# The mixing of a tile one tile later in TensorE's order, in the eight attentions of a four-layer decoder

## The chip, the cores and the metric

The kernel runs on one core of one Trainium2 chip. The metric is the device time of one execution in microseconds (us), as the median of several runs. A core has five engines that run unsynchronized and wait for each other by semaphores: TensorE (PE in the profile, its weight loads PEld), VectorE (DVE), ScalarE (ACT), GpSimd (POOL) and SyncE (SP).

## The reference, cut to what matters

A decoder of four layers on x of (16, 64, 128), with a source ctx of the same shape. Each layer is a self attention, a cross attention and a feed-forward block, each on the normalized stream and added to it. Eight of these steps are a softmax attention with 16 heads of 8 features over 64 keys:

```python
q, k, v = (h @ Wq + bq), (m @ Wk + bk), (m @ Wv + bv)        # 16 heads of 8
attn = softmax(einsum("bqhd,bkhd->bhqk", q, k) * scale + bias)
x = x + einsum("bhqk,bkhd->bqhd", attn, v).reshape(B, T, D) @ Wo + bo
```

They differ in what is added to the scores. Three have nothing (layer 0 self, layer 2 cross, layer 3 cross). Layer 0 cross adds a relative-position table ("rel"), layer 1 self and the attention in layer 1's feed-forward block a mask ("strict", "causal"). Layer 1 cross holds two, one over the source with a mask of keys ("src") and one over the target with a table ("tgt"). The other blocks (expert layers, an LSTM, a delta-rule network, a quantized feed-forward) are not touched by the change.

## The kernel before, in words

The 1024 tokens lie as 8 tiles of 128 rows; a tile holds two sequences of 64. The weights and the residual stream X stay in on-chip memory. The kernel is a chain of phases, and each phase is a block with one instruction list per engine. A phase begins when all engines have ended the one before. Inside a phase nothing but semaphores orders the engines: each works through its own list in order, and an instruction that waits holds up all that stand behind it on its engine.

An attention is one phase, the function `attend`. The work on tile t passes through these steps:

- POOL `mask_keys(t)`: keys of the tile spread over the head groups.
- PE `scores(t)`: first the added term, if there is one (L734, L737 or L745), then 16 matmuls (L757), into banks 0 to 3.
- DVE `shift(t)`: the maximum over keys (L815), then scores minus maximum (L816), which signals `subbed`. Banks 0 to 3 exist once, so `scores(t+1)` waits for `subbed` of tile t.
- ACT `exponent(t)`: exp (L861), signals `exped`.
- PE `turn_probs(t)`: 8 transposes (L770) in two halves, signal `turned`.
- ACT `copy_probs(t)`: two copies (L855), one for each half, into the buffer `PT[t % 2]`, signal `copied`.
- PE `mix(t)`: 32 matmuls of probabilities with values (L783) into bank 6, signals `mixed`. It waits for `copied` of its tile and for `normed` of the tile before.
- DVE `normalize_mix(t)`: reciprocal of the sums (L823; with "strict" one more step, L825), then the product (L828), signals `normed`.
- PE `turn_out(t)`: one transpose (L793) into bank 7. It waits for `normed` of t and for `added` of tile t-1.
- ACT `copy_out(t)`: copy (L870, or L872 with a bias), signals `ocopied`.
- PE `project_out(t)`: the output projection (L799) into bank 7, signals `projected`.
- DVE `add(t)`: the sum with the residual (L835), signals `added`; then the statistics of tile t-1 for the next normalization (L842).

The order on each engine is written out by hand with `stages`. It runs over steps 0, 1, 2, ...; in each step it goes through a list of pairs (stage, lag) and emits the stage for tile step - lag, if there is such a tile. The lists before are

```python
PE:  stages((scores, 0), (turn_out, 2), (turn_probs, 1), (project_out, 2), (mix, 1))
DVE: stages((shift, 0), (add, 2), (normalize_mix, 1))
ACT: stages((exponent, 0), (copy_out, 1), (copy_probs, 0))
```

`busy(pe, bank, n)` emits n idle products: matmuls of 512 columns (L293) whose result nobody reads. They stand after `scores(0)` (8), before `turn_out` of the last tile (3), before its `project_out` (1) and behind that (3).

Of the kernel before, what the change touches and what calls it, by code (L numbers as in the profile page):

```python
# [27 lines left out]
TILES = TOK // P  # L28
# [121 lines left out]
def decoder_kernel(nc, d, out, first=0, last=12):  # L150
# [19 lines left out]
    with ctx:  # L170
# [120 lines left out]
        def busy(pe, bank, n):  # L291
            for _ in range(n):
                pe.matmul(PS[:, bank, :].rearrange("p (r k) -> p r k", r=4), onesb[:, :],  # L293
                          identb[:, :].unsqueeze(1).broadcast_to([P, 4, P]), start=True, stop=True)
# [395 lines left out]
        def attend(wo, dst, bias=None, bias_row=None, value_bias=None, fresh=False, load=None, root=True, behind=None):  # L690
# [3 lines left out]

            LAST = TILES + 2
            with phase("masked", "scored", "vec", "subbed", "exped", "turned", "copied", "mixed", "normed",
                       "oturned", "ocopied", "projected", "added", "based", "behind") as (block, s):
                four = lambda a: a.rearrange("p (g r k) -> p g r k", g=4, r=4)  # L700
# [2 lines left out]
                def stages(*order):  # L703

                    for step in range(LAST):
                        for stage, lag in order:
# [20 lines left out]
                @block.tensor  # L727
                def _(pe):
                    def add_bias(t, g):

                        o = PS[:, g, 0:256].rearrange("p (r k) -> p r k", r=4)
                        if bias in ("causal", "strict"):
                            m = (causalb if bias == "causal" else strictb)[:, :]
                            pe.matmul(o, identb[:, :], m.unsqueeze(1).broadcast_to([P, 4, SEQ]), start=True, stop=False)  # L734
                        elif bias == "src":
                            rows = slice(32 * g, 32 * g + PER)
                            pe.matmul(o, cst("two")[rows, :], SRC[rows, t, :].unsqueeze(1).broadcast_to([PER, 4, SEQ]),  # L737
                                      start=True, stop=False)
                        elif bias is not None:
                            for i in range(4):  # L740
                                rows = slice(32 * i, 32 * i + 32)
                                to = slice(32 * ((i + g) % 4), 32 * ((i + g) % 4) + 32)
                                a = REL[rows, g, :, :] if bias == "rel" else \
                                    w("c_tgt_odd" if g % 2 else "c_tgt_even")[rows, :].unsqueeze(1).broadcast_to([32, 4, SEQ])
                                pe.matmul(o[to], ident[rows, rows], a, start=True, stop=False)  # L745

                    def scores(t):
                        if t > 0:
                            pe.wait_ge(s["masked"], t)
                            pe.wait_ge(s["subbed"], t)  # L750
                        for g in range(4):
                            add_bias(t, g)
                        for b in range(PER):
                            q = slice(b * SEQ, (b + 1) * SEQ)
                            for g in range(4):
                                rows = slice(32 * g, 32 * g + 32)
                                mm = pe.matmul(PS[q, g, 0:256].rearrange("p (r k) -> p r k", r=4),  # L757
                                               QT[rows, t * P + b * SEQ:t * P + (b + 1) * SEQ], KM[t][rows, :, q],
                                               start=bias is None, stop=True)
                        mm.then_inc(s["scored"], 1)  # L760
                        if t == 0:
                            busy(pe, 7, 8)

                    def turn_probs(t):
                        pe.wait_ge(s["exped"], t + 1)
                        for half in range(2):
                            if t > 0:
                                pe.wait_ge(s["copied"], 2 * t - 1 + half)
                            for j in range(4 * half, 4 * half + 4):
                                mm = pe.transpose(PS[:, 4 + half, (j % 4) * P:(j % 4 + 1) * P],  # L770
                                                  EX[t % 3][:, j * P:(j + 1) * P], ident)
                            mm.then_inc(s["turned"], 1)

                    def mix(t):

                        if t > 0:
                            pe.wait_ge(s["normed"], t)
                        for half in range(2):
                            pe.wait_ge(s["copied"], 2 * t + 1 + half)
                            for j in range(4 * half, 4 * half + 4):  # L780
                                for b in range(PER):
                                    q = slice(b * SEQ, (b + 1) * SEQ)
                                    mm = pe.matmul(mixed[q, 2 * j:2 * j + 2, :], PT[t % 2][:, j, q],  # L783
                                                   VD[:, PER * t + b, j, :, :], start=True, stop=True)
                        mm.then_inc(s["mixed"], 1)

                    def turn_out(t):
                        if t == TILES - 1:
                            busy(pe, 0, 3)
                        pe.wait_ge(s["normed"], t + 1)  # L790
                        if t > 0:
                            pe.wait_ge(s["added"], t)
                        pe.transpose(PS[:, 7, P:2 * P], ON[t % 2], ident).then_inc(s["oturned"], 1)  # L793

                    def project_out(t):
                        if t == TILES - 1:
                            busy(pe, 0, 1)
                        pe.wait_ge(s["ocopied"], t + 1)
                        pe.matmul(PS[:, 7, 0:P], OT[t % 2], wo, start=True, stop=True).then_inc(s["projected"], 1)  # L799
                        if t == TILES - 1:  # L800
                            busy(pe, 0, 3)

                    stages((scores, 0), (turn_out, 2), (turn_probs, 1), (project_out, 2), (mix, 1))

                @block.vector
                def _(dve):
                    c = Chain(dve, s["vec"])

                    def shift(t):
                        S = PS[:, 0:4, 0:256].rearrange("p g (r k) -> p g r k", r=4)  # L810
                        dve.wait_ge(s["scored"], t + 1)
                        if t > 2:
                            dve.wait_ge(s["turned"], 2 * (t - 2))
                        m = MX[t % 2].rearrange("p (g r) -> p g r", g=4)
                        c.step(dve.tensor_reduce(m, S, AX.X, ALU.max))  # L815
                        dve.tensor_tensor(four(EX[t % 3]), S, m.unsqueeze(3).broadcast_to([P, 4, 4, SEQ]), ALU.subtract)\  # L816
                            .then_inc(s["subbed"], 1)

                    def normalize_mix(t):

                        r = RI[t % 2]
                        dve.wait_ge(s["mixed"], t + 1)
                        c.step(dve.reciprocal(r, mixed[:, :, HD]))  # L823
                        if bias == "strict":
                            c.step(dve.tensor_scalar(r, r, cst("notfirst"), None, ALU.mult))  # L825
                        if t > 1:
                            dve.wait_ge(s["oturned"], t - 1)
                        dve.tensor_tensor(ON[t % 2].rearrange("p (h e) -> p h e", e=HD), mixed[:, :, 0:HD],  # L828
                                          r.unsqueeze(2).broadcast_to([P, HEADS, HD]), ALU.mult).then_inc(s["normed"], 1)

                    def add(t):
                        if t == 0 and bias_row is not None:
                            dve.wait_ge(s["based"], 1)
                        dve.wait_ge(s["projected"], t + 1)
                        dve.tensor_tensor(dst[:, t, :], dst[:, t, :], PS[:, 7, 0:P], ALU.add).then_inc(s["added"], 1)  # L835
                        if t > 0:
                            count(t - 1)

                    def count(t):

                        dve.wait_ge(s["added"], t + 1)
                        c.mark(dve.bn_stats(stats[:, t, :], dst[:, t, :]))  # L842

                    stages((shift, 0), (add, 2), (normalize_mix, 1))
                    count(TILES - 1)
                    c.join()

                @block.scalar
                def _(act):
# [22 lines left out]
                            ins = act.activation(OT[t % 2], PS[:, 7, P:2 * P], ACT.Identity, bias=value_bias)  # L872
                        ins.then_inc(s["ocopied"], 1)

                    stages((exponent, 0), (copy_out, 1), (copy_probs, 0))

        def lstm_scales(pool, sem):
            gates = lambda a: a.rearrange("p (q g u) -> p q g u", q=4, g=4)
# [1726 lines left out]
```

## Time and profile before

| | |
|---|---|
| median of 3 runs | 1422.39 us (1406.78, 1422.39, 1424.89) |
| profiled execution, its own time | 1408.83 us |
| its span, first to last instruction | 1407.0 us |
| TensorE busy | 1122.9 us (80%) |
| VectorE busy | 758.2 us (54%) |
| ScalarE busy | 541.6 us (38%) |
| GpSimd busy | 297.4 us (21%) |
| mean granted TensorE clock | 0.938 of full speed |

The span leaves 1.83 us of the profiled execution's own time outside. The profiled execution stands with the fastest of the three runs, about 14 us under the median. Start times in the rows below count from the start of the span. The eight attentions lie at about 42 to 76 us (no added term), 83 to 124 ("rel"), 281 to 319 ("strict"), 328 to 367 ("src"), 375 to 415 ("tgt"), 602 to 640 ("causal"), 766 to 800 and 1312 to 1346 us (no added term).

### The profile page before, as it was taken

What the parts mean: (1) busy time and instruction counts of PE and PEld (TensorE: products, weight loads), DVE (VectorE), ACT (ScalarE), POOL (GpSimd) and SP (SyncE); (2) the same over time, 40 slices, a digit from 0 to 9 for tenths busy, and PEclk for the clock granted to TensorE, in tenths of its full rate; (3) what the DMA queues carried; (4) which work ended last, traced back from release to release, by engine and by line L of the source; (5) the groups of instructions that cost most, each with busy time, mean ns of one, the idle gap of its engine ahead of it and who ended that gap; (6) DMA issues with size and microseconds to landing.
All of it is one profiled execution on the core that took longest, in us unless ns stands there. A gap on an engine that the chain in (4) does not pass through costs nothing. (4 is left out here: it accounts for less than half of the span.)

```text
span 1407.0 us, 33221 instructions
## 1 busy us (share of the span) xinstructions
PE 1122.9 (80%) x13976; PEld 743.2 (53%) x13976; DVE 758.2 (54%) x2078; ACT 541.6 (38%) x966; POOL 297.4 (21%) x278
## 2 busy tenths in 40 slices
PE   5888999888887777883668966847999999987863
PEld 3555444365564443562544623734777777775532
DVE  6756233486555443564035773334466666673867
ACT  3555222254342223252323501214555554533552
POOL 1220000022200000022322004442444444430300
PEclk9999999999999998996789987979999999999996
DMA  5400777000000000004210024221000000000000
GB/s 215 144 2 32 179 192 190 15 2 2 2 2 2 2 2 1 1 2 148 57 51 2 23 80 136 53 57 68 3 2 3 2 2 3 2 3 0 2 1 15
DMA packets 31268, 59.84 MB, mean 43 GB/s; under 512 B 4456, under 2 KB 19432, under 8 KB 30768
## 3 DMA queue, kind: packets, MB, share of 16 engines
q1 hardware_dynamic: 25872, 46.52, 11.4%
q10 hardware_dynamic: 2688, 6.70, 1.3%
q0 software_dynamic: 2560, 4.49, 1.0%
q8 instruction: 111, 1.82, 0.5%
q14 instruction: 37, 0.30, 0.1%
HBM read 52.42 MB, written 9.77 MB: 44 GB/s over the span
## 5 line engine op out<-in xcount | busy, mean ns | idle before, releaser
L293 PE MATMUL PS<-identb,onesb 128*128 128x512 bf16 x519 | 146.0, 418 | 104.0 <-PEq L166 43.1
L433 POOL TENSOR_TENSOR BIG<-KT,CS 128x512 f32<-128x512 f32 x64 | 65.9, 1059 | 455.8 <-DVE KT L546 214.6
L293 PEld LDWEIGHTS PS<-identb,onesb 128*128 128x128 bf16 x519 | 50.3, 107 | 169.5 <-issue 72.2
L815 DVE TENSOR_REDUCE BIG<-PS 128x16 f32<-128x1024 f32 x64 | 78.4, 1225 | 55.6 <-PE PS L757 53.8
L861 ACT ACTIVATE BIG<-BIG 128x1024 f32<-128x1024 f32 x64 | 67.7, 1057 | 61.3 <-DVE BIG L816 61.3
L1574 DVE TENSOR_TENSOR BIG<-BIG 128x1024 f32<-128x1024 f32 x32 | 39.2, 1226 | 78.9 <-ACT BIG L1566 66.6
L783 PE MATMUL PS<-VD,BIG 128*64 128x18 f32 x2048 | 71.4, 212 | 11.9 <-ACT BIG L855 10.9
L816 DVE TENSOR_TENSOR BIG<-PS,BIG 128x1024 f32<-128x1024 f32 x64 | 78.4, 1224 | 2.2
L783 PEld LDWEIGHTS PS<-VD,BIG 128*64 128x64 f32 x2048 | 66.7, 138 | 22.8 <-issue 18.9
L855 ACT ACTIVATE BIG<-PS 128x512 f32<-128x512 f32 x128 | 69.5, 594 | 19.7 <-PE PS L770 18.3
L770 PE MATMUL PS<-CS,BIG 128*128 128x128 f32 x512 | 68.1, 276 | 0.9 <-ACT BIG L861 0.9
L1566 ACT ACTIVATE BIG<-PS 128x1024 f32<-128x1024 f32 x32 | 32.8, 1024 | 80.6 <-PE PS L1544 80.6
L1868 PE MATMUL PS<-BIG,HT 128*128 128x512 f32 x128 | 59.1, 615 | 3.5 <-ACT BIG L2019 3.5
L1527 PE MATMUL PS<-BIG 128*128 128x512 f32 x128 | 60.4, 594 | 1.9 <-DVE BIG L1574 1.9
L1544 PE MATMUL PS<-HT,BIG 128*128 128x512 f32 x128 | 60.0, 592 | 0.0
L770 PEld LDWEIGHTS PS<-CS,BIG 128*128 128x128 f32 x512 | 56.5, 141 | 5.8 <-ACT BIG L861 4.2
L1648 PE MATMUL PS<-WT,BIG 128*16 128x128 f32 x504 | 26.8, 286 | 34.3 <-DVE BIG L1694 33.8
L1887 PE MATMUL PS<-BIG,EXTRA 64*64 64x64 f32 x1280 | 47.0, 219 | 4.0 <-POOL EXTRA L2123 4.0
L2019 ACT ACTIVATE BIG<-PS 128x512 f32<-128x512 f32 x64 | 37.8, 598 | 31.2 <-PE PS L1868 31.2
L757 PE MATMUL PS<-BIG,QT 32*64 32x256 f32 x1024 | 44.6, 399 | 3.6 <-DVE BIG L816 2.7
L1198 PE MATMUL PS<-KT,BIG 128*128 128x160 f32 (+1 forms) x192 | 36.4, 332 | 11.5 <-issue 5.0
L1683 DVE SCALAR_TENSOR_TENSOR BIG<-BIG 128x64 f32<-128x64 f32 x64 | 17.9, 279 | 50.1 <-ACT BIG L1667 50.1
(452 smaller groups left out, 2363.1 us busy)
## 6 DMA issues: line engine op xcount, KB each, us to landing
BIG<-gates_dram SPq DMA_DIRECT2D x64, 256.0 KB, 4.3
BIG<-L2f_w_dram SPq DMA_DIRECT2D x48, 128.0 KB, 2.8
WT<-weights_dram ACTq DMA_DIRECT2D x1, 4685.5 KB
BIG<-L0f_w_dram SPq DMA_DIRECT2D x16, 256.0 KB, 3.4
BIG<-L1f_w_dram SPq DMA_DIRECT2D x16, 256.0 KB, 5.8
BIG<-L3a_w_dram SPq DMA_DIRECT2D x1, 2048.0 KB, 8.0
xs_dram<-slots_dram SPq DMA_DIRECT2D x1, 1300.0 KB, 13.3
EXTRA<-xs_dram SPq DMA_DIRECT2D x15, 81.2 KB, 2.1
```

Source lines behind the costliest of these rows:

```text
L293: pe.matmul(PS[:, bank, :].rearrange("p (r k) -> p r k", r=4), onesb[:, :], identb[:, :].unsqueeze(1).broadcast_to([P, 4, P]), start=True, ...
L433: return pool.tensor_tensor(KM[t], KT[:, t * P:(t + 1) * P].unsqueeze(1).broadcast_to([P, GROUPS, P]), cst("gmask").unsqueeze(2).broadcast ...
L770: mm = pe.transpose(PS[:, 4 + half, (j % 4) * P:(j % 4 + 1) * P], EX[t % 3][:, j * P:(j + 1) * P], ident)
L783: mm = pe.matmul(mixed[q, 2 * j:2 * j + 2, :], PT[t % 2][:, j, q], VD[:, PER * t + b, j, :, :], start=True, stop=True)
L815: c.step(dve.tensor_reduce(m, S, AX.X, ALU.max))
L816: dve.tensor_tensor(four(EX[t % 3]), S, m.unsqueeze(3).broadcast_to([P, 4, 4, SEQ]), ALU.subtract)\
L855: act.activation(PT[t % 2][:, 4 * half:4 * half + 4, :], PS[:, 4 + half, :].rearrange("p (j q) -> p j q", j=4), ACT.Copy)\
L861: act.activation(EX[t % 3], EX[t % 3], ACT.Exp).then_inc(s["exped"], 1)
L1527: pe.matmul(PS[:, 6 + h, :], W2[u][:, c * P:(c + 1) * P], HID[c % 2][:, h * HALF:(h + 1) * HALF], start=False, stop=False, skip_group_chec ...
L1544: mm = pe.matmul(PS[:, 2 * (c % 2) + h, :], W1[unit % 2][:, c * P:(c + 1) * P], HT[:, h * HALF:(h + 1) * HALF], start=True, stop=True)
L1868: pe.matmul(PS[:, project_bank[t], :], HT[:, t * P:(t + 1) * P], W4[:, bass.ts(h, HALF)], start=True, stop=True).then_inc(s["projected"], 1)
L1887: mm = pe.matmul(place(bank, rows, t), blocks(left)[rows, t, :], blocks(right)[rows, t, :], start=True, stop=True)
```

## The change

TensorE's order within a step becomes `scores` of tile t, `turn_out` of t-3, `mix` of t-2, `turn_probs` of t-1, `project_out` of t-3. So the mixing, the output transpose and the projection of a tile all come one step later, and the mixing stands ahead of the turning of the next tile's probabilities. VectorE normalizes the mix of t-2 and then adds t-3, in that order; ScalarE's `copy_out` comes one step later. Each attention has one step more (`LAST`). The idle products at the very end of each attention go from 3 to 1. In the attention over the source alone, 4 idle products are added behind `scores(0)`, 2 ahead of `scores(2)` and 2 ahead of `mix(0)`.

```diff
-            LAST = TILES + 2
+            LAST = TILES + 3
...
                     def scores(t):
+                        if t == 2 and bias == "src":
+                            busy(pe, 7, 2)
                         if t > 0:
                             pe.wait_ge(s["masked"], t)
                             pe.wait_ge(s["subbed"], t)
...
                         if t == 0:
-                            busy(pe, 7, 8)
+                            busy(pe, 7, 12 if bias == "src" else 8)
...
                         if t > 0:
                             pe.wait_ge(s["normed"], t)
+                        elif bias == "src":
+                            busy(pe, 7, 2)
                         for half in range(2):
                             pe.wait_ge(s["copied"], 2 * t + 1 + half)
...
                         if t == TILES - 1:
-                            busy(pe, 0, 3)
-
-                    stages((scores, 0), (turn_out, 2), (turn_probs, 1), (project_out, 2), (mix, 1))
+                            busy(pe, 0, 1)
+
+                    stages((scores, 0), (turn_out, 3), (mix, 2), (turn_probs, 1), (project_out, 3))
...
-                    stages((shift, 0), (add, 2), (normalize_mix, 1))
+                    stages((shift, 0), (normalize_mix, 2), (add, 3))
...
-                    stages((exponent, 0), (copy_out, 1), (copy_probs, 0))
+                    stages((exponent, 0), (copy_out, 2), (copy_probs, 0))
```

## Rows read from the trace of the kernel before

**Rows 1.** Timeline, VectorE: start us, us, instruction; first and last L815 of attentions, one third.

```profile
42.91 1.23 DVE L815 TENSOR_REDUCE BIG<-PS 128x16 f32<-128x1024 f32 x1 [5.09 <-PE PS L757]
...
67.46 1.23 DVE L815 TENSOR_REDUCE BIG<-PS 128x16 f32<-128x1024 f32 x1
...
766.69 1.23 DVE L815 TENSOR_REDUCE BIG<-PS 128x16 f32<-128x1024 f32 x1 [1.71 <-PE PS L757]
...
773.52 1.23 DVE L815 TENSOR_REDUCE BIG<-PS 128x16 f32<-128x1024 f32 x1
...
1312.34 1.23 DVE L815 TENSOR_REDUCE BIG<-PS 128x16 f32<-128x1024 f32 x1 [1.65 <-PE PS L757]
...
1336.57 1.23 DVE L815 TENSOR_REDUCE BIG<-PS 128x16 f32<-128x1024 f32 x1
```

**Rows 2.** Timeline, all engines, one tile in the middle of an attention without added term.

```profile
786.66 0.69 PE L757 MATMUL PS<-BIG,QT 32*64 32x256 f32 x16
...
787.06 0.29 DVE L828 TENSOR_TENSOR BIG<-PS,BIG 128x128 f32<-128x128 f32 x1
787.40 0.14 PEld L793 LDWEIGHTS PS<-CS,BIG 128*128 128x128 f32 x1 [0.51 <-DVE BIG L828]
...
787.60 1.09 PE L770 MATMUL PS<-CS,BIG 128*128 128x128 f32 x8
...
788.35 1.08 ACT L855 ACTIVATE BIG<-PS 128x512 f32<-128x512 f32 x2 [0.30 <-PE PS L770]
...
788.71 1.23 DVE L816 TENSOR_TENSOR BIG<-PS,BIG 128x1024 f32<-128x1024 f32 x1
...
789.09 1.11 PE L783 MATMUL PS<-VD,BIG 128*64 128x18 f32 x32 [0.18 <-ACT BIG L855]
...
790.13 0.69 PE L757 MATMUL PS<-BIG,QT 32*64 32x256 f32 x16
790.25 0.24 DVE L823 RECIPROCAL BIG<-PS 128x16 f32<-128x16 f32 x1
...
790.93 1.22 DVE L815 TENSOR_REDUCE BIG<-PS 128x16 f32<-128x1024 f32 x1
```

**Rows 3.** Timeline, all engines, one tile of the attention over the source.

```profile
355.74 1.23 DVE L816 TENSOR_TENSOR BIG<-PS,BIG 128x1024 f32<-128x1024 f32 x1
...
357.11 0.71 PE L737 MATMUL PS<-SRC,CS 2*128 2x256 f32 x8
...
358.55 1.22 DVE L815 TENSOR_REDUCE BIG<-PS 128x16 f32<-128x1024 f32 x1 [0.70 <-PE PS L757]
```

**Rows 4.** Timeline, all engines, end of the attention of rows 2, from the last L816.

```profile
792.18 1.22 DVE L816 TENSOR_TENSOR BIG<-PS,BIG 128x1024 f32<-128x1024 f32 x1
...
793.33 0.28 DVE L835 TENSOR_TENSOR X<-X,PS 128x128 f32<-128x128 f32 x1
...
794.55 1.09 PE L770 MATMUL PS<-CS,BIG 128*128 128x128 f32 x8
...
795.48 0.39 PE L799 MATMUL PS<-WT,BIG 128*128 128x128 f32 x2
795.91 0.29 DVE L835 TENSOR_TENSOR X<-X,PS 128x128 f32<-128x128 f32 x1 [1.59 <-PE PS L799]
...
796.05 1.11 PE L783 MATMUL PS<-VD,BIG 128*64 128x18 f32 x32 [0.18 <-ACT BIG L855]
...
797.84 0.33 PE L793 MATMUL PS<-CS,BIG 128*128 128x128 f32 x1
```

**Rows 5.** Timeline, TensorE, first tiles of the attention over the source.

```profile
329.89 1.90 PE L293 MATMUL PS<-identb,onesb 128*128 128x512 bf16 x8
...
332.69 0.71 PE L737 MATMUL PS<-SRC,CS 2*128 2x256 f32 x8 [0.91 <-DVE BIG L816]
```

**Rows 6.** Stretches: from:to, length, PE busy (instructions), granted clock, DMA share, GB/s.

```profile
45.35:48.77 3.42, 2.67 (x54) 1.00 1.12 415
...
427.64:431.06 3.42, 2.05 (x41) 1.00 0.00 0
431.06:434.47 3.41, 3.41 (x40) 0.50 0.02 5
```

## The prediction

> **What bounds the kernel now.** TensorE is busy for 80% of the span, so the first thought is that its time is what counts. But the change moves work inside the eight attentions and takes none away, so what matters is which wait ends last there. I read, in this order: the granted clock over time (every one of the eight attentions ran at the full level), then the starts of L815, the first VectorE step of a tile, as the beat of each attention, then all engines' timeline over one tile and over the end of an attention.
>
> The beat. In the three attentions without added term L815 repeats every 3.42 us in the first tiles (766.69 to 773.52, two tiles in 6.83 [rows 1]) and every 3.48 us later (from 790.93 [rows 2] and the first L815 at 766.69 [rows 1] the seven intervals sum to 24.24). With an added term the beat is 4.07, as in the attention over the source.
>
> Two loops compete for it. **Loop A** runs through banks 0 to 3, which exist once: L815, then L816, whose end releases the scores of the next tile, whose end releases L815. Without added term: L816 at 788.71 ends at 789.94, scores at 790.13, L815 at 790.93 [rows 2]. With one: L816 at 355.74 ends at 356.97, the added term at 357.11, L815 at 358.55 [rows 3]; the release takes 0.14 there against 0.19 without. **Loop B** is the one that the change cuts: L828 at 787.06, turn_out at 787.40 (its load sat idle for it), transposes 787.60, copies 788.35, mixing 789.09, reciprocal 790.25, which is 3.19, and 0.28 more to the next L828 [rows 2], 3.47 in all. So without added term loop B (and the mixing that the scores queue behind) sets 3.48 where loop A alone would give the 3.42 of the first tiles. With an added term loop A is the longer one by itself, since the term stands in loop A and TensorE starts it right after L816.
>
> **The change part by part.**
>
> *The loops.* With the mixing a tile later all that TensorE waits for between two scores was made in the step before, so loop B is gone. Without added term the beat falls to loop A's 3.42; seven intervals take 23.94. Saved: 24.55 - 23.94 = 0.61 in layer 0's (67.46 less 42.91), 24.24 - 23.94 = 0.30 in layer 2's, and 24.23 - 23.94 = 0.29 in layer 3's [rows 1, 2]. **1.2 us** in all. In the five with an added term nothing: loop A stays as it is. What is next: TensorE's own work in a step, scores to turn_out 0.74, turn_out 0.20, transposes 0.93, projection and mixing together about 1.35 (788.52 to the next scores, less the wait for the copies), some 3.2 [rows 2], and VectorE's list, some 3.3 by my estimate (two long steps of 1.2 each [rows 2] and four short ones at 0.2 to 0.3). Both fit under 3.42, with little to spare.
>
> *The ramp.* The first mixing leaves step 1, where it ran while VectorE held the scores back, so it costs nothing there and finds room in step 2. Eight idle products take 1.90, so the 4 added ones at most 0.95: they would end at 332.74 instead of 331.79, and the next TensorE work starts at 332.69, released by VectorE [rows 5]; 0.05 at most. The two pairs stand in steps 2 where TensorE waits for VectorE anyway: nothing.
>
> *The end of an attention.* Here I find the cost. Take layer 2's, from the last L816 at 792.18 [rows 4].
> 1. Before, the last transposes start at 794.55 [rows 4], as soon as exp is done. In the new order `turn_out` of tile 5 and `mix` of tile 6 stand ahead of them, and `turn_out(5)` waits for `added` of tile 4. VectorE comes to that add late: it now stands behind `normalize_mix(5)`. VectorE takes up what follows L816 at 793.33 [rows 4]; plus 0.28 to L828 [rows 2], plus 0.20 for the issue of the add and 0.29 for it: 794.10. turn_out at 794.16, mixing some 0.19 behind it (787.40 to 787.60 [rows 2]) at 794.35, and its 1.04 (789.09 to 790.13 [rows 2]) leaves the transposes at 795.39. That is **0.84 later**. ScalarE's exp, 0.3 later too because the copies of tile 6 come later, is hidden in it.
> 2. Transposes to projection 0.93 and projection to add 0.43 (794.55, 795.48, 795.91 [rows 4]): `add(5)` at 796.75, done at 797.04. `turn_out(6)` waits for it (797.10), and `mix(7)` stands behind `turn_out(6)`: 797.29, though its copies would let it start at 795.39 + 1.50 = 796.89 (794.55 to 796.05). Before it started at 796.05 [rows 4]. Now **1.24 later**.
> 3. Mixing to reciprocal 1.16 [rows 2], the reciprocal at 798.45, L828 at 798.73; `add(6)` is behind it on VectorE, at 798.93, done at 799.22. `turn_out(7)` waits for that and for the three idle products, which now stand behind `project_out(6)`: 799.28 against 797.84 [rows 4]. **1.44 later**, and all behind it moves along unchanged (copy, projection, add, two statistics).
>
> The three idle products at the very end become one; they end before VectorE's last statistics, so this gives nothing. The same chain of waits stands in all eight attentions; in the one over the source the last tiles have the same form, and with "strict" one more small VectorE step stands in it, which I leave out. Eight times 1.44 is **11.5 us**. The lower bound of this term is nothing, if what is delayed would have waited anyway, and the upper is the whole length of a late mixing and the two adds, about 2 us each: 16.
>
> By one rule of the Trainium skill (TensorE: Matmul & The Clock Gate, "The mechanism") TensorE's window lets a weight load be pulled ahead of matmuls still in flight if it does not conflict with them. In this trace the load of L793 starts only with the wait's end, after 0.51 us idle [rows 2]; were it pulled ahead of waits, each of the two delayed mixings would start some 0.14 earlier, and the sum would be 2.2 us less. The row decides: I take nothing off.
>
> *Clock.* The ramp is emptier now. In a stretch like 45.35 to 48.77 TensorE was busy 2.67 [rows 6]; without the mixing (1.11 [rows 2]) about 1.6 to 1.8 stay. Elsewhere the granted clock fell to the lower level (1.2 of 2.4 GHz) after a stretch with 2.05 busy [rows 6], so a fall in some ramps can't be excluded. No row shows an attention at the lower level. Its price is bounded by nothing, where waits cover it, and by half the 3.2 of a tile's TensorE work for a stretch of 3.41: about 1.6 us for each. I take nothing and keep both ends for the range.
>
> **Sum.** -1.2 + 11.5 = +10.3 us against the profiled 1408.8: 1419.1. The four executions of before stand in two groups, 1406.8 and 1408.8, and 1422.4 and 1424.9; I have no row that tells why, and the changed kernel will likely show both. I add the sum to their mean, 1415.7: **1426**, a slowdown of 0.7%. A measurement of this kernel tells about 2% (28 us) from no change, so my forecast is "within 2%".
>
> **The rivals.**
> 1. *The end costs nothing and only the loops gain.* For it: exp and the copies are 0.3 late by themselves, and VectorE might come to the adds earlier than I reckon. Against it: the waits of `turn_out` on `added` are in the code and each link has its row. It gives -1.2: 1414.5.
> 2. *TensorE's list becomes the bound of the loops.* Work of 3.2 plus two waits of some 0.1 is close to 3.42; then the beat stays at 3.48 and 1.2 is not saved: 1427.2. It costs little either way.
> 3. *The clock falls in every ramp* (the side slower than before). Scores and transposes alone fill step 1. Eight stretches of 1.6 are 12.8: 1439. It decides the sign beyond 2% only from (28.4 - 10.3)/8 = 2.3 us for each attention, that is from more than one low stretch in each; with two, 1452.
> 4. *The gain reaches all eight.* If the starts of scores with an added term were held by TensorE's order rather than by L816, those beats could fall from 4.07 to TensorE's own 3.2 plus about 0.65 for the term: 0.2 in 35 intervals, -7; with rival 1's end it gives 1407.5, the one case on the faster side. Against it: that work starts 0.14 after L816's end [rows 3].
> 5. *The change doesn't do what it says*: the added idle products in one ramp change no granted clock, as it was full there already. Likely, and worth nothing in either case.
>
> **How the numbers follow.** Forecast with loops saved or not (rival 2 differs by 1.2 us) 0.72; rival 1 0.12; rival 3 0.10, of which 0.04 beyond 2%; rival 4 0.06, of which 0.01 to 0.02 beyond 2% if other parts move too. The sum with its unknown terms runs from +4 (half the cost at the ends) to +15; laid over the two groups, 1407.8 and 1423.6, it spans 1412 to 1439. Rival 1 in the lower group reaches 1407. I give 1408 to 1440. Faster by over 2%: 0.02. Within 2%: 0.94. Slower by over 2%: 0.04.
>
> **What would show it in the profile after.** L815 every 3.42 us in the three plain attentions and still 4.07 over the source. From the last L816 to the last L793 7.05 us instead of 5.66 [rows 4]; idle time of L793 and of the mixing put down to L835, not L828; the last L783 no longer released by ScalarE's copy. The granted clock at the full level in the ramps. I would be wrong if VectorE reaches `add(4)` before L816's end, or if transposes of the last tile still follow exp at once, or if the clock falls in the ramps, which would show as L815 intervals above 3.5 in tiles 1 to 3.

## The result, and the profile after

The changed kernel takes 1442.87 us (median of 10 runs, 1439.75 to 1447.64) against 1409.4 us before (10 runs, 1404.35 to 1424.89): a ratio of 1.021, 95% interval 1.0166 to 1.0254. It is slower by 33.5 us in the medians. The interval lies on both sides of the 2% that divides "same" from "slower", so that it is slower is clear, and that it is slower by more than 2% is not. All ratios with an interval, here and below, leave out runs that took over 1.5% longer than the fastest of their kernel, and they need not be the quotient of the medians. The profiled execution took 1443.4 us, with a span of 1441.5 against 1407.0, so 34.5 us are to be found.

The page of the changed kernel, total busy time and the granted clock over 40 slices, and last the same line of clock from the page of the kernel before:

```profile
PE 1144.8 (79%) x13968; PEld 759.8 (53%) x13968; DVE 758.6 (53%) x2078; ACT 535.1 (37%) x966; POOL 296.5 (21%) x278
...
PEclk8999999997599999999598999987999999999996
...
PEclk9999999999999998996789987979999999999996
```

TensorE works 22 us longer with eight instructions fewer. The tenth and the eleventh slice, at 324 to 396 us, are at 7 and 5 tenths (9 stands for 90% or more): that is the attention over the source, which ran at the full level before.

Now the beat, as before from the starts of the first VectorE step (here L819; the lines are four lower). VectorE's timeline, start us, us, in a plain attention after (layer 2), the lines that answer to [rows 2]:

```profile
820.41 1.22 DVE L819 TENSOR_REDUCE BIG<-PS 128x16 f32<-128x1024 f32 x1
821.67 1.22 DVE L820 TENSOR_TENSOR BIG<-PS,BIG 128x1024 f32<-128x1024 f32 x1
822.81 0.25 DVE L827 RECIPROCAL BIG<-PS 128x16 f32<-128x16 f32 x1
...
823.49 0.29 DVE L846 BATCH_NORM_STATS2 stats<-X 128x6 f32<-128x128 f32 x1
823.82 1.23 DVE L819 TENSOR_REDUCE BIG<-PS 128x16 f32<-128x1024 f32 x1
```

The beat is 3.41 where [rows 2] had 3.48: loop B is gone, and VectorE's short steps fit between two shifts. Seven intervals take 23.90 in layer 2 and in layer 3, and 24.05 in layer 0 (one interval of 3.56). That is 1.2 us in all, as reckoned.

The same view over the source, TensorE's part of it and the first steps of VectorE:

```profile
336.62 1.23 DVE L819 TENSOR_REDUCE BIG<-PS 128x16 f32<-128x1024 f32 x1 [2.31 <-PE PS L759]
340.69 1.22 DVE L819 TENSOR_REDUCE BIG<-PS 128x16 f32<-128x1024 f32 x1 [1.58 <-PE PS L759]
344.76 1.23 DVE L819 TENSOR_REDUCE BIG<-PS 128x16 f32<-128x1024 f32 x1 [1.59 <-PE PS L759]
351.62 1.22 DVE L819 TENSOR_REDUCE BIG<-PS 128x16 f32<-128x1024 f32 x1 [3.63 <-PE PS L759]
...
343.32 0.71 PE L737 MATMUL PS<-SRC,CS 2*128 2x256 f32 x8 [1.28 <-DVE BIG L820]
344.58 0.94 PE L293 MATMUL PS<-identb,onesb 128*128 128x512 bf16 x2
345.45 1.90 PE L787 MATMUL PS<-VD,BIG 128*64 128x18 f32 x32
347.29 1.97 PE L772 MATMUL PS<-CS,BIG 128*128 128x128 f32 x8
```

Two beats of 4.07, then 6.86 and 6.82 until the end; the mixing that took 1.11 [rows 2] takes 1.90. The stretches show why (from:to, length, PE busy, granted clock, DMA share, GB/s; the columns of the other engines stand between):

```profile
313.90:317.40 3.50, 2.36 (x43) 2.05 (x42) 2.02 (x9) 2.14 (x4) 0.00 (x0) 1.00 0.00 0
317.40:320.80 3.40, 2.93 (x35) 2.44 (x35) 0.78 (x3) 2.54 (x4) 0.00 (x0) 0.50 0.01 2
...
341.30:344.70 3.40, 2.12 (x30) 0.92 (x29) 1.84 (x2) 2.05 (x3) 2.56 (x3) 1.00 0.00 0
344.70:348.10 3.40, 3.40 (x38) 2.61 (x37) 3.00 (x4) 0.00 (x0) 0.00 (x0) 0.50 0.00 0
...
361.80:399.30 37.50, 35.71 (x299) 24.83 (x297) 13.45 (x31) 11.76 (x20) 0.00 (x0) 0.50 0.01 2
399.30:402.70 3.40, 3.40 (x68) 2.44 (x67) 2.56 (x3) 1.33 (x2) 1.04 (x1) 1.00 0.00 0
```

The clock fell at 344.7, behind a stretch with TensorE busy 2.12 of 3.40, in the ramp where the first mixing used to be, and came back only at 399.3, in the projections of the next step. TensorE was busy for 52.8 of these 54.6 us. It had fallen once already, at 317.4 for 6.8 us, in the end of the attention before ("strict").

Last the end of an attention, all engines, layer 2, the lines that answer to [rows 4]:

```profile
825.08 1.23 DVE L820 TENSOR_TENSOR BIG<-PS,BIG 128x1024 f32<-128x1024 f32 x1
...
826.71 0.28 DVE L839 TENSOR_TENSOR X<-X,PS 128x128 f32<-128x128 f32 x1
...
827.11 0.14 PEld L797 LDWEIGHTS PS<-CS,BIG 128*128 128x128 f32 x1 [0.99 <-DVE BIG L832]
827.14 0.30 PE L797 MATMUL PS<-CS,BIG 128*128 128x128 f32 x1 [0.83 <-DVE X L839]
...
828.41 1.09 PE L772 MATMUL PS<-CS,BIG 128*128 128x128 f32 x8
...
830.20 0.30 PE L797 MATMUL PS<-CS,BIG 128*128 128x128 f32 x1 [0.47 <-DVE X L839]
...
830.43 1.11 PE L787 MATMUL PS<-VD,BIG 128*64 128x18 f32 x32
...
832.52 0.30 PE L797 MATMUL PS<-CS,BIG 128*128 128x128 f32 x1
```

The output transpose L797 waits for the add L839, twice, with everything behind it. From the last L820: last transposes at 3.33 (before 2.37), last mixing at 5.35 (3.87), last output transpose at 7.44 (5.66).

From the starts of the first and last L819 and of the last statistics in each attention, in us against before:

| attention | seven beats | end | of the end: at the lower clock |
|---|---|---|---|
| layer 0 self | -0.50 | +1.75 | |
| layer 0 cross, "rel" | 0.0 | +1.76 | |
| layer 1 self, "strict" | 0.0 | +4.10 | 2.3 |
| layer 1 over the source | +13.8 | +7.57 | 5.8 |
| layer 1 over the target | 0.0 | +1.76 | |
| layer 1, "causal" | 0.0 | +1.75 | |
| layer 2 cross | -0.34 | +1.75 | |
| layer 3 cross | -0.33 | +1.75 | |

The way from the attention over the source to the next takes 1.7 longer too (still low at first). So: loops -1.2, eight ends of 1.75 are 14.0, and the lower clock 13.8 + 5.8 + 1.7 + 2.3 = 23.6. That is 36.4; the stretches between the attentions, where the clock also changes from run to run, give 1.9 back.

### The profile page after: what moved, and what is told of

Same layout as the page of the kernel before. It is cut to its first block and busy times, and to the rows that moved or that the text cites. A ratio compares the mean times of both kernels' runs of the same rounds, so it can differ in the third digit from the quotient of the medians.

```text
span 1441.5 us, 33205 instructions
## 1 busy us (share of the span) xinstructions
PE 1144.8 (79%) x13968; PEld 759.8 (53%) x13968; DVE 758.6 (53%) x2078; ACT 535.1 (37%) x966; POOL 296.5 (21%) x278
## 5 line engine op out<-in xcount | busy, mean ns | idle before, releaser
L819 DVE TENSOR_REDUCE BIG<-PS 128x16 f32<-128x1024 f32 x64 | 78.4, 1225 | 69.7 <-PE PS L759 69.4
L820 DVE TENSOR_TENSOR BIG<-PS,BIG 128x1024 f32<-128x1024 f32 x64 | 78.4, 1224 | 2.2
L787 PE MATMUL PS<-VD,BIG 128*64 128x18 f32 x2048 | 78.6, 221 | 0.1
L787 PEld LDWEIGHTS PS<-VD,BIG 128*64 128x64 f32 x2048 | 72.0, 150 | 11.3 <-issue 5.5
L772 PE MATMUL PS<-CS,BIG 128*128 128x128 f32 x512 | 76.3, 296 | 0.9 <-ACT BIG L865 0.9
L772 PEld LDWEIGHTS PS<-CS,BIG 128*128 128x128 f32 x512 | 60.0, 150 | 5.9 <-ACT BIG L865 4.2
L1652 PE MATMUL PS<-WT,BIG 128*16 128x128 f32 x504 | 26.4, 282 | 36.6 <-DVE BIG L1698 36.4
L1891 PEld LDWEIGHTS PS<-BIG,EXTRA 64*64 64x64 f32 x1280 | 42.0, 135 | 5.1 <-POOL EXTRA L2127 5.1
```

The source lines that it names most:

```text
L1891: mm = pe.matmul(place(bank, rows, t), blocks(left)[rows, t, :], blocks(right)[rows, t, :], start=True, stop=True)
```

## The experiments

Each kernel ran beside the kernel before on the same chip. Changed kernel here: 1.021 of before, 1442.87 us. The diffs are against the changed kernel unless the text says otherwise. An end is counted in this section up to the start of the last but one statistics, 0.20 us less than in the table above: 10.09 in a plain attention of the changed kernel, 8.34 before.

**The order without the idle products.** All edits of the idle products undone.

```diff
-                        if t == 2 and bias == "src":
-                            busy(pe, 7, 2)
...
-                            busy(pe, 7, 12 if bias == "src" else 8)
+                            busy(pe, 7, 8)
...
-                        elif bias == "src":
-                            busy(pe, 7, 2)
...
-                            busy(pe, 0, 1)
+                            busy(pe, 0, 3)
```

> The changed kernel with its new order alone: the idle products as before (8 behind the first scores, none added in the attention over the source, 3 at the end of each attention). Theory 1 (the emptier ramp lets the granted clock fall, and the new list can't raise it again): the clock falls in the attention over the source here too, its beat is 6.8 us instead of 4.07, and the whole kernel takes 1436 to 1448 us. Theory 2 (the added idle products move the work so that the clock falls): the clock stays full there, the beat is 4.07, and only the longer ends remain: some 8 x 1.75 - 1.2 = 13 us over the kernel before, 1418 to 1424.

1446.7 us (4 runs), ratio 1.0247 (1.0176 to 1.0319). The order alone makes the whole loss; theory 2 falls. Its stretches, same columns, first in the ramp of layer 0's self attention, then in "strict", then over the source:

```profile
46.70:50.10 3.40, 2.09 (x52) 1.71 (x53) 2.43 (x3) 1.72 (x3) 3.40 (x5) 1.00 0.80 294
50.10:63.80 13.70, 13.54 (x141) 9.94 (x138) 8.22 (x14) 6.83 (x11) 0.81 (x1) 0.50 0.42 137
63.80:67.20 3.40, 3.21 (x67) 2.54 (x59) 3.14 (x6) 1.75 (x5) 0.00 (x0) 1.00 0.00 0
...
295.90:299.30 3.40, 1.68 (x27) 0.86 (x26) 2.02 (x2) 2.14 (x3) 3.40 (x4) 1.00 0.00 0
299.30:309.50 10.20, 10.20 (x106) 8.47 (x105) 6.28 (x10) 3.37 (x6) 0.55 (x1) 0.50 0.01 2
...
357.30:401.70 44.40, 43.43 (x417) 32.04 (x414) 18.89 (x38) 15.22 (x26) 0.00 (x0) 0.50 0.00 1
```

Five of the eight ramps fell in this execution. In four the clock came back after 3.4 to 13.7 us, and their seven beats took 0.8 to 4.8 us more than in the changed kernel. Only over the source did it stay low to the end.

**The idle products without the order.** The same edits made to the kernel before.

> The kernel before with the changed idle products alone (12 instead of 8, 2 and 2 in the ramp of the attention over the source; 1 instead of 3 at each end) and the old order. Theory 1: no attention falls to the lower level, beats of 4.07 and 3.48, the time within 0.5% of before. Theory 2: the idle products themselves bring the fall, 20 us more. If the shorter tail of idle products matters, phases behind the attentions lose a stretch at the lower level, 1 to 2 us each.

1408.42 us (10 runs), ratio 0.9986 (0.9949 to 1.0022). No attention falls. The one trace of the added products is a beat of 4.30 instead of 4.07 over the source. They cost 0.2 us there, and the shorter tail costs nothing that can be seen.

**The old order over the source alone.** The diff is against the kernel before.

```diff
+            old = bias == "src"
...
+                    if old:
+                        stages((scores, 0), (turn_out, 2), (turn_probs, 1), (project_out, 2), (mix, 1))
+                    else:
+                        stages((scores, 0), (turn_out, 3), (mix, 2), (turn_probs, 1), (project_out, 3))
```

(VectorE's and ScalarE's lists and `LAST` likewise, and 8 idle products and no added ones there.)

> The changed kernel, but the attention over the source has the old order and the old idle products in its ramp; the other seven are changed. Theory 1: the whole of the beat of 6.8 goes, 13.8 us of the loop and 7 to 8 of its end and what follows, so 21 us less than the changed kernel: 1419 to 1424. A rival, that the lower level comes from what runs ahead of this attention (the late fall at the end of the one before), expects the old order to run at the lower level here as well: 1436 or more.

1426.35 us (10 runs), ratio 1.0101 (1.0059 to 1.0144), some 17 us under the changed kernel; 21 were expected. Over the source the seven beats are back at 28.49 and the end at 8.43, which is 21 us less in that attention; "strict" and "causal" fell in their ramps here and took 3.4 and 0.7 us more. The rival of the expectation isn't settled by this trace: it named the late fall at the end of "strict", and here the clock fell in the ramp of "strict" (beats of 5.62 and 5.73) and was full at its end. The order alone settles a part of it. There "strict" ended at the full clock, and so did the way to the next attention, which begins at 345.1, and over the source the clock fell all the same:

```profile
309.50:353.90 44.40, 38.12 (x545) 24.87 (x544) 28.73 (x68) 22.23 (x37) 9.06 (x9) 1.00 0.01 2
```

So the late fall is not needed for the one over the source. Whether it helps is open, as the runs with the changed kernel's own ramp show further down.

**A burst in the middle.** 16 idle products ahead of the scores of tile 4 over the source.

```diff
+                        if t == 4 and bias == "src":
+                            busy(pe, 0, 16)
```

> The changed kernel with a burst of 16 idle products ahead of the scores of tile 4 in the attention over the source. Theory 1a (two stable states: once raised, the clock stays up under the new list as it does in the other seven attentions): the clock rises during the burst (6.8 us of products at the lower level), tiles behind it run at 4.07, and the kernel is some 5 to 15 us faster than the changed one. Theory 1b (the new list with this added term can't hold the full level): it falls again within a few tiles, and the kernel is as slow or up to 7 us slower.

1429.8 us (4 runs), ratio 1.0135 (1.0066 to 1.0203). Its stretches:

```profile
341.90:345.30 3.40, 2.12 (x29) 0.82 (x28) 1.78 (x3) 1.95 (x3) 2.46 (x3) 1.00 0.00 0
345.30:359.00 13.70, 13.70 (x116) 9.37 (x115) 6.15 (x9) 4.64 (x7) 0.00 (x0) 0.50 0.00 1
359.00:362.40 3.40, 3.40 (x35) 1.33 (x32) 0.00 (x0) 0.00 (x0) 0.00 (x0) 1.00 0.00 0
362.40:389.00 26.60, 23.42 (x370) 16.91 (x364) 16.55 (x36) 11.66 (x21) 0.00 (x0) 1.00 0.01 2
```

and the burst itself in TensorE's timeline:

```profile
356.28 4.95 PE L293 MATMUL PS<-identb,onesb 128*128 128x512 bf16 x16
361.16 0.71 PE L737 MATMUL PS<-SRC,CS 2*128 2x256 f32 x8
```

The clock rises 2.7 us into the burst and stays up to the end: the beat with the burst in it takes 10.57, then come three beats of 4.07 and an end of 10.18. Theory 1a holds: the new list can hold the full level over the source, and by itself it didn't raise it here. The attention has two states with the same instructions.

**The ramp filled over the source.** 8 instead of 2 idle products ahead of `scores(2)`.

```diff
-                            busy(pe, 7, 2)
+                            busy(pe, 7, 8)
```

> The changed kernel with 8 idle products instead of 2 ahead of the scores of tile 2 in the attention over the source, where TensorE stood idle for 1.28 us. They take 1.7 us, so up to 0.4 may show in that one beat. Theory 1 (the idle ramp causes the fall of the clock): no fall there, beat 4.07 throughout, the end of this attention some 10.2 us instead of 16.0, the kernel about 20 us faster than the changed one, 1420 to 1426. Theory 2 (some later thing, as the sparse first columns of the added term, brings the fall): still low, as slow as the changed kernel.

1421.12 us (4 runs, 1414.79 to 1431.5), ratio 1.0111 (1.0031 to 1.019). TensorE in that ramp:

```profile
339.52 1.89 PE L293 MATMUL PS<-identb,onesb 128*128 128x512 bf16 x8
341.40 0.71 PE L737 MATMUL PS<-SRC,CS 2*128 2x256 f32 x8
```

No fall, seven beats of 4.07 (28.49), an end of 10.18: some 22 us come back in the medians (21 us in this execution, from the start of that attention to the next) for six idle products that end as the scores are released. "Strict" and "causal" fell for one stretch each in this execution, 0.8 us apiece.

**The waits of the ends.** Output transposes of the last three tiles into bank 2: `turned_out(t)` is that bank for them and bank 7 for the others, and ScalarE's `copy_out` reads from it.

```diff
-                        if t > 0:
+                        if t >= TILES - 3:
+                            pe.wait_ge(s["subbed"], TILES)
+                        elif t > 0:
                             pe.wait_ge(s["added"], t)
-                        pe.transpose(PS[:, 7, P:2 * P], ON[t % 2], ident).then_inc(s["oturned"], 1)
+                        pe.transpose(turned_out(t), ON[t % 2], ident).then_inc(s["oturned"], 1)
...
+                        if t >= TILES - 3:
+                            pe.wait_ge(s["added"], t)
                         pe.matmul(PS[:, 7, 0:P], OT[t % 2], wo, start=True, stop=True).then_inc(s["projected"], 1)
```

> The changed kernel, but the output transposes of the last three tiles of each attention go to bank 2, which is free once the last shift has read it, and so no longer wait for the add of the tile before (the projection does). Theory A (my chain: the waits of turn_out on the add hold up the mixing and the turning behind them): the last transposes start with the end of exp, the last mixing 1.1 us earlier, and an end takes about 9.0 instead of 10.09 us in every attention at the full clock; the kernel some 8 to 10 us faster than the changed one. Rival B (the ends are long because ScalarE's exp and copies come late): the ends stay within 0.3 of 10.09.

1432.26 us (median of all ten runs, which lie between 1413.5 and 1456.55), ratio 1.0111 (1.0058 to 1.0164) from the six fastest. The ends at the full clock take 9.21 instead of 10.09. In layer 2's, from the last shift on:

```profile
808.59 1.23 DVE L825 TENSOR_TENSOR BIG<-PS,BIG 128x1024 f32<-128x1024 f32 x1
...
811.67 1.09 PE L773 MATMUL PS<-CS,BIG 128*128 128x128 f32 x8
...
813.16 1.11 PE L788 MATMUL PS<-VD,BIG 128*64 128x18 f32 x32
...
815.18 0.27 PE L800 MATMUL PS<-CS,BIG 128*128 128x128 f32 x1
```

The last transposes come at 3.08 (3.33 with the wait, 2.37 before), the last mixing at 4.57 (5.35, 3.87), the last output transpose at 6.59 (7.44, 5.66). So half of the longer end (0.88 of 1.75) is the wait for the add, as theory A has it, and rival B falls; the other half stays, as the rows have it, since the output transpose of tile 5 now waits for `normalize_mix` (0.73 us idle put down to it) and the mixing of tile 6 still stands ahead of the last transposes. The gain in the mixing was 0.78, not 1.1. This execution also shows that the lock, a fall from which the attention doesn't come back by itself, is not the source attention's own. The attention with "rel" fell in its ramp and stayed low through all its tiles, until 4.6 us behind its last L824:

```profile
92.70:96.10 3.40, 1.72 (x58) 0.78 (x57) 1.77 (x3) 1.92 (x3) 3.38 (x4) 1.00 0.02 5
96.10:133.60 37.50, 37.50 (x495) 26.76 (x492) 19.18 (x32) 13.18 (x23) 0.00 (x0) 0.50 0.01 2
```

And over the source the clock held here (seven beats of 4.07), with a stretch in the ramp as sparse as the one behind which it fell in the changed kernel:

```profile
350.40:353.80 3.40, 2.12 (x30) 0.92 (x29) 1.85 (x2) 2.06 (x3) 2.57 (x3) 1.00 0.00 0
```

TensorE's list is the changed kernel's there up to the last three tiles. So a sparse ramp makes a fall possible and not certain. The run with the add first, below, has the same list and held there too. In both, "strict" had ended at the full clock; in the two executions of this list that fell, the changed kernel's and the burst's, it had not. These are four executions, and they don't show what decides.

**Both, with all ramps filled.** The kernel with the freed bank, with 12 idle products behind the first scores, 6 (8 over the source) ahead of `scores(2)` and 2 ahead of the first mixing in every attention.

> The kernel with the freed bank at the ends (the run before, e6_bank), and idle products in the ramps of all eight attentions: 12 behind the first scores, 6 ahead of the scores of tile 2 (8 over the source), 2 ahead of the first mixing. Theory 1 with A: no attention falls to the lower level, beats 3.42 in the plain ones and 3.95 to 4.08 in the others from the first tile, ends of 9.2; what stays over the kernel before is 8 x 0.87 - 1.2 = 5.8 us: 1412 to 1417, without runs far above. If the falls have another cause than the empty ramp, the scatter of e6_bank (1413 to 1457) stays.

1410.3 us (10 runs, 1406.02 to 1415.26) against 1403.63 us, ratio 1.0037 (1.0007 to 1.0067). In the profiled execution all eight attentions ran at a granted clock of 1.00, with beats of 3.42, 3.95, 4.07 and 4.08 and ends of 9.2 to 9.6. What stays, 5.2 us by the ratio and 6.7 by the medians, fits the 5.8 that the ends and the loops leave. The ten runs lie within 10 us where those with the freed bank alone lay within 43. As only the idle products in the ramps were added, the falls came from the emptier ramps.

**The old order in a bare ramp.** The kernel before, without the 8 idle products behind the first scores over the source.

> The kernel before without the 8 idle products behind the first scores in the attention over the source. It asks whether the old order locks at the lower level as well once the clock has fallen in the ramp. If the lock belongs to the list with this added term in any order: beats of 6 to 7 us until the end of the attention, some 20 us more than before. If it belongs to the new order alone: either no fall or a fall of one to three stretches with beats back at 4.07 behind it, 0 to 5 us more.

1413.54 us (one run). The old order falls as well, and comes back:

```profile
329.70:333.10 3.40, 0.93 (x24) 0.23 (x16) 2.33 (x2) 0.84 (x1) 3.14 (x4) 1.00 0.00 0
333.10:350.20 17.10, 16.83 (x164) 12.00 (x165) 8.16 (x12) 6.72 (x10) 4.88 (x5) 0.50 0.01 2
350.20:353.60 3.40, 3.40 (x66) 2.53 (x65) 2.18 (x6) 1.99 (x4) 0.00 (x0) 1.00 0.00 0
```

The seven beats take 34.54 (5.06, 5.99, 6.62, 4.66, then 4.07), 6 us more: a little over the 0 to 5 expected if the lock belongs to the new order, far under the 20 if it doesn't. It is one execution; it does not prove that the old order never locks. The end of "strict" fell here as well (0.50 from 312.6 to 319.5), under the old order, so the 2.3 us that the table books for it need not be the change's.

**Without the added term.** The order alone as above, and the mask of keys left out over the source: its 8 matmuls are not computed (the mask holds zeros).

> The new order with the idle products as before, and the mask of keys left out of the attention over the source (its 8 matmuls of 2 rows; the mask holds zeros). It asks whether the lower level persists because of that added term. If so: the clock falls in the ramp, perhaps, but comes back within four stretches as in the plain attentions, beats of some 5.65 while low and 3.42 behind; that attention is some 20 us shorter than with the term. If the term doesn't matter: low until its end, beats of 5.65, only 8 us shorter.

1417.67 us (one run). The clock did not fall there at all (seven beats 23.91, end 10.21), so the run can't say whether the term keeps the clock down.

**VectorE's add first.**

```diff
-                    stages((shift, 0), (normalize_mix, 2), (add, 3))
+                    stages((shift, 0), (add, 3), (normalize_mix, 2))
```

> The changed kernel with VectorE's add ahead of its normalize_mix in each step, as it was before. My chain has the first wait of the end on the add behind normalize_mix: here that link is 0.5 us shorter (last transposes 0.3 to 0.5 earlier), but normalize_mix of tile 6 stands behind the add of tile 5, which waits for its projection, so the last mixing and the last output transpose gain nothing or lose up to 0.4. Ends of 10.0 to 10.5 instead of 10.09. The loops stay at 3.42 and 4.07. The rival B (ScalarE late) expects no change in any link.

1434.78 us (one run). I was wrong here. The ends at the full clock take 11.5 to 11.8 us (12.3 in "strict"), some 1.5 more than in the changed kernel, and in the plain attentions the beat goes to 3.69. Over the source the clock held in all seven beats. VectorE then TensorE in layer 2's:

```profile
816.40 0.29 DVE L839 TENSOR_TENSOR X<-X,PS 128x128 f32<-128x128 f32 x1 [0.33 <-PE PS L803]
...
820.09 0.29 DVE L839 TENSOR_TENSOR X<-X,PS 128x128 f32<-128x128 f32 x1 [2.71 <-PE PS L803]
...
817.43 0.33 PE L797 MATMUL PS<-CS,BIG 128*128 128x128 f32 x1 [1.07 <-DVE BIG L832]
821.12 0.33 PE L797 MATMUL PS<-CS,BIG 128*128 128x128 f32 x1 [1.07 <-DVE BIG L832]
```

The add now waits for a projection that TensorE issues last in its step, `normalize_mix` stands behind it, and the next output transpose waits for that: a new loop. The change had to swap VectorE's list.

## Why the prediction came out as it did

The forecast was 1426 us, +0.7%, "within 2%"; the measurement is +2.1% and 1443 us, above the named 1440. The direction and the mechanism at the ends were right. The clock, taken at nothing, was the largest term: 23.6 us in the profiled execution, against 14.0 for the ends.

- *Loops*: right to a tenth in the sum. -1.2 reckoned, -1.2 measured; the five with an added term unchanged (two of them, "strict" and "causal", at 3.95 and not at the 4.07 that the text gives all five).
- *Ends*: the right chain, 1.44 reckoned and 1.75 measured for each, 11.5 against 14.0. The links measured 0.96, 1.48 and 1.78 where the text has 0.84, 1.24 and 1.44: each wait and each step behind it took about a tenth more than I gave it. (The text's sign for the last link, 7.05 us, is a slip: its own chain gives 7.10, and 7.44 was measured.) The freed bank shows the wait for the add at work.
- *Idle products*: right. In the changed kernel's beats they cost nothing (4.07 and 4.07), under the old order 0.2 us, and alone they change nothing in the time.
- *Clock*: this step failed. The text took nothing and bounded the price by half of TensorE's work in one stretch, 1.6 us for an attention. The fall was seen coming, from the mixing that leaves the ramp, but not that it would stay. The sign that the text names for it came: a beat of 6.86 from tile 2 to tile 3 over the source. Over the source it cost 21 us (13.8 + 5.8 + 1.7): 16 stretches, not one. The rival "the clock falls in every ramp" had the right place and the wrong form: one fall that lasts cost 21 us, where eight that pass were priced at 12.8 (the four that passed with the order alone cost 0.8 to 4.8 each). Its price should have been this attention at the lower level from tile 2 on, about 2.75 us for each of five beats and more in the end.
- *The base*: I added the sum to the mean of two groups of runs of before, 1415.7, where ten runs have their median at 1409.4. That hid some 6 us of the error.

On the weight loads the traces go on agreeing with the row: the load of the waiting L797 starts at 827.11, with its matmul at 827.14, not ahead of the wait.

On the clock, the falls in the ramps shown here came behind sparse stretches (TensorE busy 0.9 to 2.1 of 3.4 us), and the rise over the source came inside a burst of idle products. The Trainium skill (TensorE: Matmul & The Clock Gate, "What's actually happening") says that the throttled state is the default and that activity releases it. The burst agrees. A list that kept TensorE busy in the profile for 37.5 of 37.5 us and was not released does not, if busy in the profile is taken for activity; here the measurement decides.

**Open**: which ramp falls in an execution, since the same list over the source fell in two and held in two. And what in the new list keeps the clock low in two attentions with an added term while the plain one, "strict" and "causal" came back within 13.7 us. At the lower level its beat is 6.8 us of unbroken TensorE work, in "strict" 5.7. The run without the term didn't fall and so couldn't tell.

## What to carry to other kernels

A step moved one place later in a pipelined list costs at every end of the pipeline (1.75 us here), through each in-order queue it is moved past, and gains in every turn of the loop only if it stood in the loop that sets the beat: work out both, times how often each occurs. For the upper bound, price a fall of the clock as the whole stage at the lower level, not as one stretch, and ask whether the stage's own list can raise it again. Where a ramp gets emptier, idle products right up to the next release are cheap insurance: with six more of them over the source the median was 22 us lower here, and with all ramps filled no run of ten lay above 1415.3.

## What the runs showed of the hardware that I had not expected

The same instruction list can run in two lasting states: over the source 4.07 us for a tile at a granted clock of 1.00, and 6.82 at 0.50 with TensorE busy without a break. 16 idle products (4.95 us) moved it from the one to the other for the rest of the attention. And a high busy share in the profile is no sign of the high state: 3.40 of 3.40 us busy in the low one, 23.42 of 26.60 in the high one. A stretch with 2.12 of 3.40 us busy was followed by a fall in the changed kernel and by none in the kernel with the freed bank.
